# Wv loaded as fp32 parts on the x queue, rounded by GpSimd, with early values made in quarters

### What is the reference?

```python
def attn(x, Wq, Wk, Wv, Wo):
    q = (x @ Wq.T).reshape(b, t, 16, 128).transpose(0, 2, 1, 3)
    q = q.reshape(b, 4, 4, t, 128)
    k = (x @ Wk.T).reshape(b, t, 4, 128).transpose(0, 2, 1, 3)
    v = (x @ Wv.T).reshape(b, t, 4, 128).transpose(0, 2, 1, 3)
    att = jnp.einsum('bkgqd,bkjd->bkgqj', q, k) / sqrt(128)
    att = softmax(jnp.where(sliding_window_and_sink, att, -inf))
    y = jnp.einsum('bkgqj,bkjd->bkgqd', att, v)
    return merge_heads(y) @ Wo.T

def ffn(h, w_gate_up, w_down):
    gate, up = jnp.split(h @ w_gate_up.T, 2, axis=-1)
    return (silu(gate) * up) @ w_down.T

x = x + layernorm(attn(layernorm(x), Wq, Wk, Wv, Wo))
x = x + layernorm(ffn(layernorm(x), w_gate_up, w_down))
```

### What was edited?

The Wv parts are loaded as fp32 into four buffers of their own, on the x queue, between the x tiles 1 to 3, and GpSimd rounds each to bf16 as it lands. The x tiles 1 to 3 come in halves and wait for nothing. The list `K1` begins with the transposes of tiles 0 to 3 and then their values, and TensorE makes these values in quarters, in the order of `OPENING`. VectorE normalises tiles 0 to 3 each right behind its statistics, and later tiles between the two halves of the next one's statistics. ScalarE makes the deviation of tile x+1 ahead of its copies of tile x, for all tiles.

```diff
+EARLY = 4
+K1 = [("t", n, y) for n in range(EARLY) for y in range(2)] + [("v", n, 0) for n in range(EARLY)]
+for _n0 in range(EARLY, 16):
     K1 += [("t", _n0, 0), ("t", _n0, 1)]
-    if _n0 <= 1:
-        K1.append(("v", _n0, 0))
-    elif _n0 >= 3:
+    if _n0 > EARLY:
         K1.append(("v", _n0 - 1, 0))
 K1.append(("v", 15, 0))
...
+OPENING = [("t", 0), ("t", 1), ("v", 0, 0), ("v", 1, 0), ("t", 2), ("v", 0, 1), ("v", 1, 1), ("v", 2, 0), ("v", 2, 1),
+           ("t", 3), ("v", 0, 2), ("v", 1, 2), ("v", 2, 2), ("v", 3, 0), ("v", 3, 1), ("v", 3, 2),
+           ("v", 0, 3), ("v", 1, 3), ("v", 2, 3), ("v", 3, 3)]
...
+    wvs = [A(f"wvs{i}", [128, 2048], F32, R0 + 8192 * i) for i in range(4)]
...
-        for n in range(1, 16):
-            if n <= 3:
-                q.wait_ge(d_wv[n], 16)
+        def load_halves(n):
+            for j in range(2):
+                q.dma_start(out=xt[n].ap()[:, 1024 * j:1024 * (j + 1)],
+                            in_=x_in[n, :, 1024 * j:1024 * (j + 1)]).then_inc(d_xh[n - 1][j], 16)
+        def load_wv(c):
+            q.dma_start(out=wvs[c].ap(), in_=wv[c, :, :]).then_inc(d_wv[c], 16)
+        load_halves(1)
+        load_wv(0)
+        load_halves(2)
+        load_wv(1)
+        load_halves(3)
+        load_wv(2)
+        load_wv(3)
+        for n in range(EARLY, 16):
...
-        g.wait_ge(d_x0[0], 16)
         for c in range(4):
-            load_wv(c)
+            g.wait_ge(d_wv[c], 16)
+            g.tensor_copy(wvb.ap()[:, 2048 * c:2048 * (c + 1)], wvs[c].ap()).then_inc(g_wv, 1)
...
+        def value_part(x, part):
+            src, at = (h1own, x) if x < 8 else (h1oth, x - 8)
+            if part == 0:
+                bank_free(("v", x, 0))
+            t.wait_ge(a_k1, I1["t", x, part // 2] + 1)
+            if x < EARLY:
+                t.wait_ge(g_wv, part + 1)
+            for c in range(4 * part, 4 * part + 4):
+                mm = t.matmul(bank(I1["v", x, 0] % 8), src.ap()[:, c * 1024 + at * 128:c * 1024 + (at + 1) * 128],
+                              wvb.ap()[:, c * 512:(c + 1) * 512],
+                              start=(c == 0), stop=(c == 15), skip_group_check=True)
+            if part == 3:
+                mm.then_inc(p_k1, 1)
...
-        for n in range(16):
-            x_stats(n)
-            if n < SERIAL:
-                h1_rows(n)
-            elif n > SERIAL:
-                h1_rows(n - 1)
+        for n in range(EARLY):
+            x_stats(n, 0, 4)
+            h1_rows(n)
+        x_stats(EARLY, 0, 4)
+        for n in range(EARLY, 15):
+            x_stats(n + 1, 0, 2)
+            h1_rows(n)
+            x_stats(n + 1, 2, 4)
         h1_rows(15)
...
-            if kind == "t" and y == 0 and SERIAL <= x < 15:
-                a.wait_ge(v_h1t, x)
+            if kind == "t" and y == 0 and x < 15:
+                if x >= 1:
+                    a.wait_ge(v_h1t, x)
                 rstd(a, x + 1)
             a.wait_ge(p_k1, i + 1)
```

More of the change, by code:

```diff
@@ L115 @@
 KS["t", 7] = _k + 1
-K1 = []
-for _n0 in range(16):
+EARLY = 4
+K1 = [("t", n, y) for n in range(EARLY) for y in range(2)] + [("v", n, 0) for n in range(EARLY)]
+for _n0 in range(EARLY, 16):
     K1 += [("t", _n0, 0), ("t", _n0, 1)]
-    if _n0 <= 1:
-        K1.append(("v", _n0, 0))
-    elif _n0 >= 3:
+    if _n0 > EARLY:
         K1.append(("v", _n0 - 1, 0))
@@ L136, in k_groups @@
     return sum(1 for e in HX[:n] if e[0] == "k")
-SERIAL = 2
 NXT = 5
@@ L358, in build_nc @@
     d_x0 = [S(f"d_x0{i}") for i in range(4)]
+    d_xh = [[S(f"d_x{n}h{j}") for j in range(2)] for n in range(1, EARLY)]
     d_xt = [S(f"d_xt{i}") for i in range(NXT)]
@@ L367, in build_nc @@
     v_mix = S("v_mix")
-    g_const = S("g_const")
+    g_const, g_wv = S("g_const"), S("g_wv")
     v_bn6, v_bn2, v_nm, v_h1t = S("v_bn6"), S("v_bn2"), S("v_nm"), S("v_h1t")
@@ L424, in sync_program @@
             q.dma_start(out=xt[n % NXT].ap(), in_=x_in[n, :, :]).then_inc(d_xt[n % NXT], 16)
-            if n == 3:
+            if n == NXT:
                 q.dma_start(out=msk.ap(), in_=mk[:, :]).then_inc(d_msk, 16)
@@ L451, in gpsimd_program @@
     def gpsimd_program(g):
-        def load_wv(c):
-            g.dma_start(out=wvb.ap()[:, 2048 * c:2048 * (c + 1)], in_=wv[c, :, :]).then_inc(d_wv[c], 16)
+        g.memset(ones.ap(), 1.0).then_inc(g_const, 1)
         g.memset(eps_sb.ap(), EPS).then_inc(g_const, 1)
-        g.memset(ones.ap(), 1.0).then_inc(g_const, 1)
-        g.wait_ge(d_x0[0], 16)
         for c in range(4):
-            load_wv(c)
+            g.wait_ge(d_wv[c], 16)
+            g.tensor_copy(wvb.ap()[:, 2048 * c:2048 * (c + 1)], wvs[c].ap()).then_inc(g_wv, 1)
         for m in range(4):
@@ L515, in tensor_program, with bank_free @@
     def tensor_program(t):
-        t.wait_ge(d_id, 16)
[L517 to L527, removed]
-            else:
[L529 to L537, removed]
+        def bank_free(e):
+            if I1[e] >= 8:
+                t.wait_ge(a_k1, I1[e] - 7)
@@ new lines, in turn @@
+        def turn(x):
+            t.wait_ge(v_h1t, x + 1)
+            for y in range(2):
+                bank_free(("t", x, y))
+                i = I1["t", x, y]
+                to = ps_hf[:, 1024 * (i % 8):1024 * (i % 8 + 1)]
+                for c in range(8):
+                    mm = t.transpose(to[:, c * 128:(c + 1) * 128],
+                                     h1t[x % 2].ap()[:, (y * 8 + c) * 128:(y * 8 + c + 1) * 128], ident.ap())
+                mm.then_inc(p_k1, 1)
[11 more added lines that the diff above has]
+            if part == 3:
+                mm.then_inc(p_k1, 1)
@@ L539, in h_raw @@
+        t.wait_ge(d_id, 16)
+        for e in OPENING:
+            if e[0] == "t":
+                turn(e[1])
+            else:
+                value_part(e[1], e[2])
+        for kind, x, y in K1[3 * EARLY:]:
+            if kind == "v":
+                for part in range(4):
+                    value_part(x, part)
+            elif y == 0:
+                turn(x)
         def h_raw(x, k_half, ts, c):
@@ L928, in vector_program, with x_stats @@
     def vector_program(v):
-        def x_stats(n):
+        def x_stats(n, first, end):
             b6 = ST[n % 2][0]
-            if n >= 2:
-                v.wait_ge(v_h1t, n - 1)
-            for j in range(4):
+            for j in range(first, end):
                 if n == 0:
                     v.wait_ge(d_x0[j], 16)
-                elif j == 0:
-                    v.wait_ge(d_xt[n % NXT], 16 * (n // NXT + (n % NXT != 0)))
+                elif n < EARLY and j % 2 == 0:
+                    v.wait_ge(d_xh[n - 1][j // 2], 16)
+                elif n >= EARLY and j == 0:
+                    v.wait_ge(d_xt[n % NXT], 16 * (n // NXT + (n % NXT == 4)))
+                if n >= 2 and j == 0:
+                    v.wait_ge(v_h1t, n - 1)
                 bn = v.bn_stats(b6.ap()[:, 6 * j:6 * j + 6], xt[n % NXT].ap()[:, 512 * j:512 * (j + 1)])
-            bn.then_inc(v_bn6, 1)
-            aggregate(v, n, b6.ap())
+            if end == 4:
+                bn.then_inc(v_bn6, 1)
+                aggregate(v, n, b6.ap())
         def h1_rows(n):
@@ L1431, in scalar_program @@
     def scalar_program(a):
-        a.wait_ge(g_const, 1)
+        a.wait_ge(g_const, 2)
         a.activation(zi.ap()[:, 0:1], eps_sb.ap(), AF.Ln).then_inc(a_tab, 1)
@@ L1435, in scalar_program @@
         for i, (kind, x, y) in enumerate(K1):
-            bk = bank(i % 8)
-            if kind == "t" and y == 0 and SERIAL <= x < 15:
-                a.wait_ge(v_h1t, x)
+            if kind == "t" and y == 0 and x < 15:
+                if x >= 1:
+                    a.wait_ge(v_h1t, x)
                 rstd(a, x + 1)
@@ L1444, in scalar_program @@
                        ps_hf[:, 1024 * (i % 8):1024 * (i % 8 + 1)]).then_inc(a_k1, 1)
[L1445 to L1448, removed]
             else:
-                a.copy(vt.ap()[:, x * 512:(x + 1) * 512], bk).then_inc(a_k1, 1)
+                a.copy(vt.ap()[:, x * 512:(x + 1) * 512], bank(i % 8)).then_inc(a_k1, 1)
         def keep_heads(x, low, late, b, signal):
```

### What did one profiled run look like?

One profiled execution on the slowest core, in us unless ns is written; L12 is line 12 of the kernel. 1 busy time (PEld: TensorE's weight loads), 2 busy tenths in 40 slices (PEclk: granted clock), 3 DMA queues, 4 the chain that ended last, 5 costly groups with the idle time before them and its releaser, 6 DMA issues.

```text
span 1671.1 us, 24633 instructions; the slowest of 8 cores (1667.6 to 1671.1 us)
## 1 busy us (share of the span) xinstructions
PE 1629.2 (97%) x7816; PEld 749.2 (45%) x7816; DVE 1073.6 (64%) x1542; ACT 612.1 (37%) x1009; POOL 124.3 (7%) x238
## 2 busy tenths in 40 slices
PE   4999999999999999999999999999999999999997
PEld 1544444444444444444444444444444444444443
DVE  4876545546764676577567657656855765686656
ACT  1643777755542221231222222122212212222256
POOL 0000100000010101010110101010100101010100
PEclk9999999999999999999999999999999999999999
DMA  8752752123485445544543654355264536537576
GB/s 222 247 90 49 117 100 39 26 51 103 150 182 121 77 76 93 103 87 71 101 85 68 102 100 92 61 101 97 56 112 90 101 51 106 96 59 116 104 212 242
DMA packets 42604, 173.76 MB, mean 104 GB/s; under 512 B 4848, under 2 KB 4976, under 8 KB 37488
## 3 DMA queue, kind: packets, MB, share of 16 engines
q0 software_dynamic: 33408, 121.65, 42.1%
q1 hardware_dynamic: 9072, 50.53, 9.1%
HBM read 277.02 MB, written 16.78 MB: 176 GB/s over the span
## 4 chain that ended last, share of the span: by engine, by line
PE 94%; DVE 2%; DMA 2%; issue 1%; ACT 1%; POOL 0%; DVEq 0%; ACTq 0%; SPq 0%; POOLq 0%
PE ps L779 44%; PE ps L785 20%; PE ps L709 6%; PE ps L696 5%; PE ps L549 4%; PE ps L906 3%; PE ps L534 3%; PE ps L749 2%; PE ps L642 2%; PE ps L671 2%; DMA xt<-x_tiles 1%; DMA wvb<-wv_pe 1%; PE ps L526 1%; DVE bn L938 1%; PE ps L682 0%
## 5 line engine op out<-in xcount | busy, mean ns | idle before, releaser
L779 PE MATMUL ps<-h,wrow 128*128 128x512 f16 x976 | 220.6, 379 | 0.0
L779 PE MATMUL ps<-h,wpair 128*128 128x512 f16 x976 | 220.6, 379 | 0.0
L779 PE MATMUL ps<-f,wpair 128*128 128x512 f16 x976 | 220.6, 379 | 0.0
L1628 ACT COPY ps<-ps 128x512 f32<-128x512 f32 x117 | 66.9, 572 | 286.1 <-PE ps L785 223.4
L1193 DVE TENSOR_TENSOR wrow<-wpair 128x2048 bf16<-128x2048 bf16 x61 | 74.7, 1224 | 136.9 <-PE ps L779 136.9
L779 PEld LDWEIGHTS ps<-h,wpair 128*128 128x128 bf16 x976 | 95.5, 98 | 115.1
L779 PEld LDWEIGHTS ps<-h,wrow 128*128 128x128 bf16 x976 | 95.5, 98 | 115.1
L779 PEld LDWEIGHTS ps<-f,wpair 128*128 128x128 bf16 x976 | 95.5, 98 | 115.2
L1324 DVE TENSOR_TENSOR out_tm<-out_tm,ps 128x512 f32<-128x512 f32 x192 | 126.9, 685 | 19.6 <-PE ps L785 18.4
L506 POOL DMA_DIRECT2D wpair<-wgu_pe x128 | 68.7, 546 | 841.1 <-PE ps L785 339.9
L1661 ACT ACTIVATE ps<-ps 128x512 f32<-128x512 f32 x61 | 35.6, 583 | 230.0 <-DVE ps L1275 230.0
(11 more groups left out here) (189 smaller groups left out, 2180.6 us busy)
## 6 DMA issues: line engine op xcount, KB each, us to landing
wpair<-wgu_pe POOLq DMA_DIRECT2D x128, 512.0 KB, 9.0
wpair<-wd_pe POOLq DMA_DIRECT2D x62, 512.0 KB, 7.8
xt<-x_tiles SPq DMA_DIRECT2D x15, 1024.0 KB, 7.5
wqp<-wq_pe POOLq DMA_DIRECT2D x16, 512.0 KB, 6.6
wob<-wo_t POOLq DMA_DIRECT2D x16, 512.0 KB, 12.4
xo<-x_tiles SPq DMA_DIRECT2D x8, 1024.0 KB, 7.2
x2s<-row SPq DMA_DIRECT2D x8, 1024.0 KB, 9.4
x2r<-x2s SPq DMA_DIRECT2D x8, 1024.0 KB, 16.2
```

The costliest lines, as they stand in the source:

```text
L779: mm = t.matmul(bk, weights[:, c * 128:(c + 1) * 128], moving(c), start=(first and c == 0), stop=(c == 7), skip_group_check=True)
L1628: a.copy(b4, b3).then_inc(a_c, 1)
```

### How fast was the old version?

| | before |
|---|---|
| median of 3 runs | 1672.82 us |
| the profiled execution, span of the slowest core | 1671.1 us |
| TensorE busy | 1629.2 us, 97% |
| VectorE busy | 1073.6 us, 64% |
| ScalarE busy | 612.1 us, 37% |
| GpSimd busy | 124.3 us, 7% |
| granted TensorE clock, slowest core | 0.999 |

### What did the forecast say?

The opening was taken to be bound by loads. It would end near 44.5 us and tile 6 come near 51.7 in place of 58.64, saving 7 us of 1672.8: 1666 us, range 1660 to 1672.

### Did it help?

The edit hardly moved the run time (+0.22%).

The changed kernel takes 1676.3 us (median of 16 runs). In some runs of either kernel one half of the chip ran at a lower clock (nine of 16 before, one of 16 after); they are left out of the ratio, which is 1.0022 to the kernel before, with a 95% interval of 1.0014 to 1.0029. The forecast was 1666 us, so both the size and the sign of the small move came out wrong.

A forecast was written before the change was run, and what follows sets the result against it.

The forecast's parts named there:

- an opening that then ends near 44.5 us: Start of the kernel: tile 3's value product begins near 37.5 us, and seven quarters taken at 7 us follow.
- the landing of the fifth tile of x, x tile 4: First loads: 9.4 MB on one queue at 336 GB/s, after about 4 us to first bytes, lands near 33 us.
- this tie: Opening: ScalarE copies tile 3's transpose only after tile 4's statistics (about 2.7 us) and deviation, so its value begins near 37.5 us.
- the loads win over 10 us: First loads: with the conversion moved off the transfer, the loads gain over 10 us, of which ScalarE's order takes some back.
- the 28 products of the last seven quarters: End of the opening on TensorE: 11 us at the slow rate, 6 us at the fast one, taken as 7.
- the second hole: Before tile 5's transpose: ScalarE copies tile 3's value before tile 5's deviation, so tile 5 comes about 3 us after the opening.
- the way from the transpose of tile 4 to that of tile 6: After the opening: about 3 us to tile 5's transpose, 3.5 us for tile 4's value, tile 6 near 51.7 us.
- GpSimd's rounding: Opening: rounding the Wv parts, taken without a row as 3 us a part, hides before 37.5 us.
- the way to the other side: Opening: GpSimd needs 8 us or more a part, last part near 47 us, time about 1675 us; no chance of its own.
- Behind tile 6 the order and the rates stay, and all later waits shift with it: Rest of the kernel after tile 6: nothing else changes, so the sum is 7 us saved of 1672.8.

### Why was the prediction wrong?

The forecast was 1666 us, from loads that end sooner and an opening that then ends near 44.5 us. The kernel took 1676.3 us. The step that failed first is the landing of the fifth tile of x, x tile 4: forecast near 33 us, it was 37.0 us. Point by point:

**The main cause: ScalarE's order ties TensorE to the landing of x tile 4, which came hardly sooner than before.** In the changed kernel ScalarE makes the deviation of tile x+1 before it copies the transpose of tile x. For tile 3 this means that the copy, and with it every product of its value and all last quarters behind, waits for x tile 4 to land, be measured and be turned into a deviation. The forecast named this tie, and its length from the landing was right: 4.5 us to the first product of tile 3 forecast, 4.8 measured. What it had wrong is the landing, and so it put that product at 37.5 us where it came at 41.82, after 5.61 us of idleness. With the copy put ahead of the deviation for the first four tiles, and nothing else changed, the kernel took 1670.48 us in place of 1676.3, 0.9986 of the kernel before: a small gain in place of a loss. x tile 4 landed no sooner there, so its landing costs this much only through ScalarE's order.

**The landing of x tile 4 was set too early.** The forecast said that the loads win over 10 us and took 9.4 MB at 336 GB/s, behind 4 us to the first bytes. On core 4 this tile landed at 37.5 us before the change and at 37.0 us after it, a win of 0.5 us. The transfers ran at 193 GB/s in the first 10 us, 280 in the next 10 and 341 only after 20 us, so 9.4 MB had been moved near 34 us, 1 us later than forecast. The other 3 us come from the bytes: until 37 us the queues moved 10.4 MB (a mean of 282 GB/s), 1 MB more than the five tiles and four Wv parts. The loads behind tile 4 on the same queue, issued from 12.65 us on, were in part served before tile 4 was complete. The late landing is 4 us of the 7.6 us by which tile 6 came late (59.32 us against 51.7 forecast).

**The clock was counted once and half; it cost more.** The forecast took 7 us for the 28 products of the last seven quarters, between a slow and a fast price. They took 8.56 us: the granted clock was 0.67 in the stretch from 40 to 50 us, so the engine ran partly at 1.2 GHz and partly at 2.4. In front of them TensorE had been idle for 5.6 us. When 26 products whose result is not used filled that hole, the same 28 took 6.21 us, and they began within 0.2 us of the same time. The Trainium skill (TensorE: Matmul & The Clock Gate, HAM oscillation) describes the pattern of idle waits on loads that leave the work behind them at the slow clock; for this hole the traces agree, with 8.56 against 6.21 us. Behind the second hole, of 2.04 us, the forecast had the fast rate. On the core that was slowest the transpose took 1.77 us in place of 1.05 and 16 products 4.60 in place of 3.62. This was so on three of eight cores (1, 2 and 4). With the first hole filled it was so on three of eight again (3, 6 and 7), with the second hole as long as before. So the slow products behind the second hole do not follow from the first hole, and what decides where they come is open.

**The second hole was foreseen, and was of the size foreseen.** ScalarE must copy the values of tiles 0 to 3 before it makes the deviation of tile 5, so tile 5 was transposed 3.1 us after tile 4 (3 forecast). That the way from the transpose of tile 4 to that of tile 6 would cost only 7.2 us was wrong by the clock alone: it took 9.1 us. With that deviation ahead of the copies, tile 6 came at 55.73 us in place of 59.32 and the kernel took 1672.07 us.

**GpSimd's rounding was rightly held to be hidden.** The 3 us a part were a guess from no row. It took 1.89 to 2.67 us a part on core 4, up to 2.97 on another, and the last part was ready at 35.55 us, 6 us before TensorE went on. So the way to the other side that the forecast named, rounding at 8 us a part, did not happen. The time came near the 1675 us that the forecast gave for it, but by other ways.

**"Behind tile 6 the order and the rates stay, and all later waits shift with it" missed about 1 us.** The order did stay, but VectorE's program is three instructions longer. VectorE pauses for about 0.4 us at fixed counts of its instructions, and this pause now falls in front of steps that TensorE waits for. Three waits that hold nobody up, put at the start of VectorE's program in the kernel before, stretched the middle of the kernel by 0.7 us on every core (1500.0 to 1500.7 us). The median went from 1672.48 to 1673.67 us, a move that lies inside the interval of its ratio. The changed kernel has 0.7 to 1.1 us more in the middle, and the same pause once more in the tail, in front of the statistics of the last tile.

In sum, for the core that was slowest after: the first stage (the values of all 16 tiles) is 1.57 us longer than on the same core before, the middle (from there to the last products) 0.66, the tail 1.5. Against the forecast, which started from the core that was slowest before, it is 7.6 us late at tile 6, and loses 0.7 us in the middle and 1.8 in the tail. Of the tail 0.35 us are the pause, and the rest was seen as a later end behind VectorE's last step. That end came 5.0 to 5.6 us behind this step on four of the eight cores, and 3.7 to 4.6 us behind it on the others. The kernel with the copy ahead has four such cores too. The two others with the same loads (tile 5's deviation ahead; the first hole filled) have none, each in one profiled execution. Its cause was not tried and stays open.

### What carries over to other kernels?

When loads are brought forward, read on which later load each engine in the chain still waits, in the order of its own program: here one deviation ahead of one copy gave back all that the earlier tiles 1 to 3 had won. Price a hole on TensorE with the slow products behind it, not by its length alone. Price the first loads of a kernel by the rate of its first microseconds, and count with them a part of the loads issued behind them: here 10.4 MB had been moved when the ninth MB-sized load was complete, and not 9.4. When the move to be measured is about 0.1%, a few more instructions on an engine can shift a fixed pause onto the chain; the same count of idle instructions in the old kernel can tell this apart.

### What did the runs show that was not expected?

VectorE can pause for about 0.4 us at every 128th instruction of its program, where nothing hides it: with the changed kernel's 3917 recorded instructions in front of the 316th at 179.2 us, the 572nd at 294.7 us, the 2236th at 1018.3 us, the 3772nd at 1608.6 us and the 3900th at 1662.7 us on core 3. In the kernel before, whose program is three instructions shorter, it falls on other steps but on the same counts (the 1340th, the 2492nd and the 2748th among them). The chain of core 3 of the changed kernel shows the last of them:

```profile
1662.26 0.40 issue
1662.65 0.71 DVE bn6r L1444
```

The Trainium skill (Runtime: NRT & Kernel Launch, Instruction fetch mechanics) says that engines fetch their programs in blocks of 256 instructions and that crossing a block is mostly hidden. That the pause comes from this fetch is not shown here. The traces have it at half that spacing, and it was not hidden where VectorE had just been released from a wait, with 0.40 us each.

VectorE and GpSimd hinder each other. The normalisation of a tile takes 1.35 us, but 3.03 us when GpSimd's rounding starts 0.06 us behind it, and the rounding itself is not longer then (1.89 us):

```profile
16.10 3.03 DVE L989 TENSOR_SCALAR h1t<-xt,bn,rs 128x2048 f16<-128x2048 f32 x1 [0.79 <-ACT rs L1473]
16.16 1.89 POOL L477 CAST wvb<-wvs 128x2048 bf16<-128x2048 f32 x1 [14.86 <-DMA wvs<-wv_pe]
```

Where the rounding starts 0.43 or 0.65 us behind it, it is the other way round: the normalisation keeps its 1.35 us, and the rounding takes 2.67 and 2.44 us. The Trainium skill (SBUF — State Buffer, Who interferes with whom) tells of a port pair that the two share and that one of them holds for a whole instruction. The traces agree in this, that one of the two keeps its time and the other is longer by about what was left of the first. TensorE waited for the tile of 16.10 us, but the chain that ended last does not pass through it.
